# Gate and up projections of a gated FFN by seven block products in place of eight

### What is the reference?

```python
h = _layernorm(x, axis=-1) * (1 + ca) + sa
x = x + ga * attn_ref(h, mask, weight, bias)      # h @ (weight with 32x32 blocks masked).T + bias, 1024x1024
h = _layernorm(x, axis=-1) * (1 + cb) + sb
# gated FFN, D_MODEL = 1024, D_FF = 2752, int32 weights with one scale per row
gate = h @ (gate_w.astype(f32) * gate_s).T
up   = h @ (up_w.astype(f32) * up_s).T
x = x + gb * ((silu(gate) * up) @ (down_w.astype(f32) * down_s).T)
```

### What was edited?

Gate and up together are one product of a 2 x 2 block matrix of weights (rows: gate, up; columns: the two halves of the contraction) with a 2 x 2 block matrix of the activations (rows: the two halves of the contraction; columns: two tiles of tokens, B11, B21 of one and B12, B22 of the other). The kernel now forms it with seven block products and the sums that Winograd's form of Strassen's scheme asks for.

- Activations: for each pair of tiles, seven combinations (B11, B21, T1, B22, T3, T2, T4), each split into hi and lo. GpSimd makes the sums, ScalarE the high parts, VectorE the low parts, within the first stage. They stay in SBUF for 1024 tokens at a time (`bc`, two halves); two of the pairs pass through HBM.
- Weights: three loaded early, the others streamed through two staging buffers and four slots (`wc`). GpSimd makes S1 to S4 from the pair of a chunk (`pair_sums`). Each chunk serves two groups, one for each half of the tokens (`GROUPS`, 42 of them). The last half chunk stays an ordinary product (80 matmuls in all, 64 before).
- A group is seven products of 8 matmuls (4 contraction chunks x hi and lo). Partial sums are copied out of a running PSUM bank (`snap1` to `snap3`) and added by VectorE.
- The product silu(gate) * up goes to HBM (`h2_d`) as hi and lo, and the down weights too (`wd_d`); the down projection is a last stage over 16 tiles, with the same number of matmuls as before (1376) and four pairs of PSUM banks in place of two.
- The loads of the modulation row for the last gate move from after the first stage into its tiles 4 and 6. The hardware loops are unrolled.

```diff
+            def sums(r):                                      # GpSimd, once for two tiles
...
+                pool.tensor_tensor(t3, b22, b12, ALU.subtract).then_inc(sums_ready, 1)
+                pool.wait_ge(sums_ready, 4 * n + 1)
+                pool.tensor_tensor(b12, b12, b11, ALU.subtract).then_inc(sums_ready, 1)
+                pool.wait_ge(sums_ready, 4 * n + 2)
+                pool.tensor_tensor(t2, b22, b12, ALU.subtract).then_inc(sums_ready, 1)
...
+                pool.tensor_tensor(b21, b21, t2, ALU.subtract).then_inc(sums_ready, 1)
...
+            def pair_sums(c):                                 # GpSimd, once for a chunk
+                w = wc[c % NWC]
+                pool.wait_ge(unit_cast, UNITS.index(("gu", c, 1)) + 1)
+                pool.tensor_tensor(w[:, S1], w[:, S3], w[:, A22], ALU.add).then_inc(pool_sum, 1)
+                pool.wait_ge(pool_sum, 3 * c + 1)
+                pool.tensor_tensor(w[:, S2], w[:, S1], w[:, A11], ALU.subtract).then_inc(pool_sum, 1)
+                pool.tensor_tensor(w[:, S3], w[:, A11], w[:, S3], ALU.subtract).then_inc(pool_sum, 1)
+                pool.wait_ge(pool_sum, 3 * c + 3)
+                pool.tensor_tensor(w[:, S4], w[:, A12], w[:, S2], ALU.subtract).then_inc(pair_ready, 1)
...
-            def gate_up(b, n, c, k):
-                pe.wait_ge(ht_loaded, 16 * BT * b + 16 * BT)
-                pe.wait_ge(pair_free, NT + n - 1)
-                for g in range(2):
-                    for kc in range(KT):
                         for s in range(2):
-                            last = pe.matmul(pA[:, 2 * k + g, :], wgu_u[:, 2 * c + g, P * kc:P * (kc + 1)], hT[:, s, kc],
-                                             start=(kc == 0 and s == 0), stop=(kc == KT - 1 and s == 1))
-                last.then_inc(gu_done, 1)
...
+            def product(ps, b, w, terms, first, done):
+                n = len(terms)
+                for i, (m, mv_) in enumerate(terms):
+                    for c in range(KT // 2):
+                        for s in range(2):
+                            begin = first and i == 0 and c == 0 and s == 0
+                            last = pe.matmul(ps, w[:, m, c], bc[b][:, mv_, s, c], start=begin,
+                                             stop=(i == n - 1 and c == KT // 2 - 1 and s == 1), skip_group_check=True)
+                last.then_inc(done, 1)
...
+            for g in range(NG):
...
+                pe.wait_ge(pair_ready, c + 1)
...
+                product(run_bank[k], b, w, [(A11, B11)], True, p1_done)
+                if g:
+                    third(g - 1)                              # waits for up2_ready, then (S4, B22) into five_bank
+                if g >= 2:
+                    pe.wait_ge(up1_ready, g - 1)
+                product(one_bank[k], b, w, [(A12, B21)], True, p2_done)
+                pe.wait_ge(snap1_ready, g + 1)
+                product(run_bank[k], b, w, [(S2, T2)], False, p6_done)
...
+                product(five_bank[k], b, w, [(S1, T1)], True, p5_done)
...
+                pe.wait_ge(snap2_ready, g + 1)
+                product(run_bank[k], b, w, [(S3, T3)], False, p7_done)
+                pe.wait_ge(gate1_ready, g + 1)
+                product(one_bank[k], b, w, [(A22, T4)], True, p4_done)
...
+            for g in range(NG + 1):                           # VectorE
...
+                if g:
+                    lo_of(g - 1, 0)
...
+                    hi_plus(gate[1], five_bank[(g - 1) % 2], snap2).then_inc(gate2_ready, 1)
+                if g < NG:
...
+                    hi_plus(gate[0], one_bank[k], snap1).then_inc(gate1_ready, 1)
+                if g:
+                    times(g - 1, 1)
+                    lo_of(g - 1, 1)
+                if g < NG:
...                                                            # transposes of the gate and up units of this group
+                    hi_plus(up[1], five_bank[k], snap3).then_inc(up2_ready, 1)
...
+                    hi_plus(up[0], one_bank[k], snap3).then_inc(up1_ready, 1)
+                    times(g, 0)
...                                                            # transpose of a unit of the down weights
```

More of the change, by code:

```diff
@@ L62, in adaln_kernel @@
     CF = FT // FC
-    UNITS_AFTER = (1, 2, 1, 2)
-    FIRST_DN = 3
-    SMALL = 208
     LO = 2048.0
     W_MAX = 128.0
+    SMALL = 208
+    LAST = NT - 1
+    NBLK = 2
+    NJ = 4
+    NC = 7
+    HE = NC * 2 * H
+    B11, B21, T1, B22, T3, T2, T4 = range(NC)
+    A11, A12, S3, A22, S1, S2, S4 = range(NC)
     x_v = data.rearrange("o (n p) d -> (o n) p d", p=P)
@@ L131, in adaln_kernel, with combos @@
[L131 to L138, removed]
+        def combos(o):
+            return at(o, 2 * HE, F16).rearrange("p (m s e) -> p m s e", m=NC, s=2)
+        SLOT_B = NC * H * 2
+        O_BC0 = 0
+        O_WC = O_BC0 + NJ * 2 * HE
+        O_STG = O_WC + 3 * SLOT_B
@@ new lines, in adaln_kernel @@
+        O_TRN = O_STG + 2 * 4 * D
+        O_GBS = O_TRN + 4 * D
+        O_X = O_GBS + 4 * D
+        O_STAGE = O_X + 3 * 2 * HE
+        O_R2 = O_STAGE + 2 * HE
+        assert 4 * KT * D + 2 * 4 * D <= 3 * 2 * HE
+        bc = [at(ob, NJ * 2 * HE, F16).rearrange("p (j m s c t) -> p m s c j t", j=NJ, m=NC, s=2, c=NJ)
+              for ob in (O_BC0, O_X)]
+        bc0 = [combos(O_BC0 + 2 * HE * j) for j in range(NJ)]
+        PLACE = [0, 1, 3, 2]
+        bc1 = [combos(O_X + 2 * HE * PLACE[j]) for j in range(NJ)]
@@ new lines, in adaln_kernel @@
+        stage = bc1[2]
+        stg = [at(O_STG + 4 * D * k, 4 * D, I32) for k in range(2)]
+        gbs = at(O_GBS, 4 * D)
+        o = O_X
+        wT = at(o, 4 * KT * D).rearrange("p (c n) -> p c n", c=KT)
+        o += 4 * KT * D
+        hT1 = [at(o + 4 * D * k, 4 * D).rearrange("p (c t) -> p c t", c=KT) for k in range(2)]
+        o = O_R2
+        O_XT = o
+        xt = [at(o + 4 * D * k, 4 * D) for k in range(2)]
+        o += 2 * 4 * D
+        O_XG = o
+        xg = [at(o + 4 * D * k, 4 * D) for k in range(2)]
@@ new lines, in adaln_kernel @@
+        o += 2 * 4 * D
+        O_X1 = o
+        x1 = [at(o + 4 * D * k, 4 * D) for k in range(2)]
+        o += 2 * 4 * D
+        O_Z1 = o
+        z1, z2 = at(o, 4 * D), at(o + 4 * D, 4 * D)
+        o += 2 * 4 * D
+        O_HF = o
+        hf = [at(o + 4 * D * k, 4 * D) for k in range(2)]
+        o += 2 * 4 * D
+        tb = at(o, 4 * D)
+        o += 4 * D
+        O_GA = o
+        ga, gab = at(o, 4 * D), at(o + 4 * D, 4 * D)
+        o += 2 * 4 * D
+        dcast = at(o, 2 * D, F16)
+        o += 2 * D
@@ new lines, in adaln_kernel @@
+        tail_silu = at(o, 4 * H)
+        o += 4 * H
+        tail_out = at(o, 2 * H, F16)
+        trn_a = at(O_TRN, 4 * D, I32)
+        wc = [at(ow, SLOT_B, F16).rearrange("p (m c f) -> p m c f", m=NC, c=NJ)
+              for ow in (O_WC, O_WC + SLOT_B, O_WC + 2 * SLOT_B, O_X1)]
+        snap1, snap2, snap3 = (at(O_XT + 4 * H * k, 4 * H) for k in range(3))
+        gate = [at(O_XG + 4 * H * k, 4 * H) for k in range(2)]
+        up = [at(O_XG + 4 * H * (2 + k), 4 * H) for k in range(2)]
+        h2o = [[at(O_GA + 4 * H * (2 * k + half), 4 * H, F16).rearrange("p (j s t) -> p s j t", j=NJ, s=2)
+                for half in range(2)] for k in range(2)]
@@ new lines, in adaln_kernel @@
+        trn_b = at(O_Z1, 4 * D, I32)
+        gb_sign = at(O_HF, 4 * D)
+        down_s_row = at(O_HF + 4 * D, 4 * D)
+        wd = at(0, 2 * (FT + 1) * D, F16).rearrange("p (c d) -> p c d", c=FT + 1)
+        HB = 2 * (2 * FT + 1) * P
+        NH = 3
+        h2i = [at(oh, HB, F16).rearrange("p (c t) -> p c t", t=P) for oh in (2 * (FT + 1) * D, O_X, O_X + HB)]
+        assert 2 * (FT + 1) * D + HB <= O_WC
+        io = [at(O_X + 2 * HB + 4 * H * k, 4 * H) for k in range(4)]
+        tmp = at(O_X + 2 * HB + 4 * 4 * H, 4 * H)
@@ L141, in adaln_kernel @@
         NM = 3
[L142 to L156, removed]
+        wst = [at(4 * QE * k, 4 * QE) for k in range(2)]
+        mst = [at(4 * QE * (2 + k), 4 * QE, I32) for k in range(2)]
+        o = 4 * 4 * QE
+        mp = [at(o + 4 * PIECE * k, 4 * PIECE) for k in range(NM)]
+        mp.append(at(o - 4 * PIECE, 4 * PIECE))
+        mp.append(at(O_WC, 4 * PIECE))
+        o += NM * 4 * PIECE
+        acc_a = at(o, 4 * D)
+        blk1 = at(o + 4 * D, 4 * P)
+        o += 4 * D + 4 * P
+        msum = [at(o + 4 * QB * KT * q, 4 * QB * KT) for q in range(NQ)]
+        assert o + 4 * QB * KT * NQ <= O_GBS
+        acc = [acc_a, hf[0], acc_a, hf[0], acc_a, gbs]
         used = [0]
@@ L200, in adaln_kernel @@
         down_s_loaded = sem("down_s_loaded")
-        piece_loaded = [sem(f"piece_loaded{k}") for k in range(NM + 3)]
+        piece_loaded = [sem(f"piece_loaded{k}") for k in range(NM + 2)]
         dve_summed = sem("dve_summed")
@@ L267, in adaln_kernel @@
[L267 to L276, removed]
+        SK = 3
+        GROUPS = [(c, b) for b in range(2) for c in range(SK)]
+        GROUPS += [(c, b) for c in range(SK, FT - SK) for b in range(2)]
```

(243 more changed lines are left out.)

837 lines of the change are left out of this document (393 added, 444 removed).

### Where does the old version spend its time?

How to read it: one execution, slowest core, us unless ns; L and a number is a source line. 1 busy time by engine, 2 the same in 40 slices (tenths; PEclk the granted TensorE clock), 3 DMA queues, 4 the chain that set the end, 5 groups by cost and what they waited for, 6 DMA issues and landing times.

```text
span 1267.0 us, 16256 instructions
## 1 busy us (share of the span) xinstructions
PE 1173.0 (93%) x4976; PEld 549.5 (43%) x4976; DVE 507.8 (40%) x645; ACT 330.3 (26%) x589; POOL 164.7 (13%) x170
## 2 busy tenths in 40 slices
PE   0476788999989999999999999999999999999998
PEld 0333443455444444444444444444444444444443
DVE  5769977866666444222222222122222222122222
ACT  2203257766643333200121210011121002111100
POOL 4415434544430000000000000000000000000000
PEclk9987899999999999999999999999999999999999
DMA  9998157887792333411000021100002110000010
GB/s 318 202 344 231 34 156 210 241 219 202 183 327 64 101 101 87 133 58 57 1 0 0 0 83 50 56 11 0 0 0 83 50 49 17 0 0 0 16 50 33
DMA packets 88549, 119.31 MB, mean 94 GB/s; under 512 B 17105, under 2 KB 59601, under 8 KB 88529
## 3 DMA queue, kind: packets, MB, share of 16 engines
q1 hardware_dynamic: 78112, 101.74, 28.5%
q0 software_dynamic: 4608, 16.78, 3.5%
q10 hardware_dynamic: 5808, 0.55, 0.4%
HBM read 93.87 MB, written 25.17 MB: 94 GB/s over the span
## 4 chain that ended last, share of the span: by engine, by line
PE 79%; DVE 10%; DMA 4%; issue 2%; SPq 2%; ACT 1%; DVEq 1%; POOL 1%; POOLq 0%; ACTq 0%
PE pA L865 43%; PE pB L883 23%; PE pA L785 10%; DVE wgu L992 2%; DMA wgu<-in_L_attn_weight 2%; PE pB L775 1%; DVE work L992 1%; DVE gbs L992 1%; DMA work<-in_L_wmod 1%; SPq L377 1%; DMA wgu<-in_L_wmod 1%; SPq L384 1%; PE pA L873 1%; DVE work L962 1%; DVE wgu L990 1%
## 5 line engine op out<-in xcount | busy, mean ns | idle before, releaser
L865 PE MATMUL pA<-work,wgu 128*128 128x512 f16 x2688 | 581.3, 379 | 4.8 <-DVE work L1137 2.9
L865 PEld LDWEIGHTS pA<-work,wgu 128*128 (+1 forms) x2688 | 262.8, 98 | 322.5 <-issue 6.3
L883 PE MATMUL pB<-work 128*128 128x512 f16 x1344 | 295.3, 379 | 1.2 <-DVE work L1137 1.2
L785 PE MATMUL pA<-work 128*128 128x512 f32 x512 | 232.5, 611 | 20.6 <-ACT work L624 11.1
L883 PEld LDWEIGHTS pB<-work 128*128 x1344 | 131.5, 98 | 159.9 <-issue 1.7
L1133 DVE SCALAR_TENSOR_TENSOR pA<-pA,small,work 128x512 f32<-128x512 f32 x84 | 63.7, 759 | 322.8 <-ACT work L700 322.8
L785 PEld LDWEIGHTS pA<-work 128*128 128x128 f32 x512 | 98.8, 197 | 139.1 <-issue 116.3
L700 ACT ACTIVATE work<-pA,small 128x512 f32<-128x512 f32 x84 | 57.6, 685 | 312.6 <-PE pA L865 312.5
L624 ACT ACTIVATE work<-pB,small 128x128 f32<-128x128 f32 x256 | 93.1, 481 | 141.7 <-PE pB L775 69.4
L1164 DVE SCALAR_TENSOR_TENSOR work<-pB,work 128x512 f32<-128x512 f32 x32 | 22.1, 692 | 225.1 <-ACT work L728 225.1
L1137 DVE SCALAR_TENSOR_TENSOR work<-work,pA 128x512 f32 (+1 forms) x84 | 57.7, 687 | 83.0 <-ACT work L702 83.0
(11 more groups left out here) (98 smaller groups left out, 458.6 us busy)
## 6 DMA issues: line engine op xcount, KB each, us to landing
wgu<-in_L_wmod SPq DMA_DIRECT2D x10, 2048.0 KB, 15.3
work<-in_L_ffn_gate_w SPq DMA_DIRECT2D x84, 128.0 KB, 5.2
work<-in_L_ffn_up_w SPq DMA_DIRECT2D x84, 128.0 KB, 5.2
work<-in_L_ffn_down_w SPq DMA_DIRECT2D x96, 112.0 KB, 2.4
work<-in_L_attn_data SPq DMA_DIRECT2D x16, 512.0 KB, 5.2
x_scratch<-work POOLq DMA_DIRECT2D x16, 512.0 KB, 5.2
h_scratch<-work POOLq DMA_DIRECT2D x16, 512.0 KB, 3.9
work<-h_scratch SPq DMA_DIRECT2D x16, 512.0 KB, 5.3
```

Source lines behind the costliest of these rows:

```text
L785: last = pe.matmul(pA[:, 2 * t.par + h, :], hT1[t.par][:, c, :], wT[:, c, h * H:(h + 1) * H], start=(c == 0), stop=(c == KT - 1))
L865: last = pe.matmul(pA[:, 2 * k + g, :], wgu_u[:, 2 * c + g, P * kc:P * (kc + 1)], hT[:, s, kc], start=(kc == 0 and s == 0), stop=(kc == KT ...
L883: pe.matmul(pB[:, 2 * k + s, :], h2[:, s, c, bass.ds(P * ts, P)], wd[:, c, k * H:(k + 1) * H], start=(c == 0), stop=(c == FT - 1 and s == 1))
```

### How fast was the old version?

| | |
|---|---|
| time, median of 3 runs (lowest to highest) | 1269.39 us (1269.1 to 1271.07) |
| span of the profiled execution | 1267.0 us |
| busy: TensorE / weight load | 1173.0 us (93%) / 549.5 us (43%) |
| busy: VectorE / ScalarE / GpSimd | 507.8 us / 330.3 us / 164.7 us |
| HBM read / written | 93.87 MB / 25.17 MB |
| chain that ended last, by engine | PE 79%, DVE 10%, DMA 4% |
| by line, gate and up / down / attention matmuls | 43% / 23% / 10% |
| first and last start of the gate and up matmuls | 362.4 us / 1183.6 us |

### What happened to the run time?

Run time went down by 3.9%.

The changed kernel takes 1220.31 us (median, 1218.98 to 1223.82) beside 1270.23 us for the kernel before on the same chip: ratio 0.9612, 95% interval 0.9596 to 0.9628. It is faster by 3.9%, some 17 us short of the 1203 us that were forecast. The profiled execution spans 1222.0 us, 45.0 us less than the one before; it was the slowest of the four of the changed kernel (1223.82 us).

A forecast was written before the change was run, and what follows sets the result against it. From 362 us on TensorE was taken to bound the kernel, by its number of matmuls. The terms summed as 1269.4 - 69.1 + 3 + 4 - 4 = about 1203 us, range 1188 to 1228.

The forecast's parts named there:

- 320 fewer gate and up matmuls at 0.2158 us, 69.1 us, all on the path: Gate and up stage: matmuls drop from 2752 to 2432, saving 69.1 us, as TensorE bounds the time there.
- The added sums, copies and transposes fit beside a group: Beside a group's 12.1 us: VectorE about 8.2 us, ScalarE about 6.5 us, GpSimd 4.8 us for two groups.
- The strongest rival: Gate and up groups: in-order VectorE, ScalarE and copies exceed 12.1 us; at 13.9 us no gain; slower given 0.06.
- 8 us of idle at the handover from the first stage to the first group, in place of 4: Before the first group: TensorE waits for the last residual and chunk 0's sums, some 8 us, 4 more than before.
- The first stage gives back 4 us as 36 of 43 weight units leave it: First stage: VectorE and ScalarE lose most weight units but gain combinations, which may save some 4 us.
- 3 us of new stalls: Gate and up groups: few TensorE stalls on PSUM bank copies, 3 us added in all.

### Why was the prediction right in its main step and too hopeful at the handover?

The cause of the measured gain, 1270.2 to 1220.3 us, is the smaller number of matmuls in a stage that TensorE alone bounds. The changed kernel forms the gate and up projections in 42 groups of seven products, 8 matmuls each. With one product of every group made twice, so that there are eight again, and all else as changed, the kernel took 1289.6 us (one execution), 21.5 us more than the kernel before beside it. The missing product was worth 69.3 us.

- *320 fewer gate and up matmuls at 0.2158 us, 69.1 us, all on the path.* Right. From the first f16 matmul to the end the kernel took 833.9 us in place of 904.6, 70.7 us less. The start-to-start time of 0.2158 us at full granted clock held for groups of 56 and for the down outputs. By the Trainium skill's page "TensorE: Matmul & The Clock Gate", Part 1, back-to-back matmuls of 512 columns start every 215.7 ns at the full clock; the trace agrees.
- *The added sums, copies and transposes fit beside a group.* Right. VectorE was forecast at 8.2 us a group and measured 7.7, ScalarE at 6.5 and measured 5.8. GpSimd was forecast at 4.8 us for two groups and measured 4.7 for one: the four sums of a chunk took 5.3 us, and its DMA issues (0.77 to 0.93 us each), which had not been counted, most of the rest; it had room for that. TensorE was busy 375 of 375 us in the steady part. The strongest rival, an in-order round of 13.9 us or more, did not happen: groups took 12.09 us.
- *8 us of idle at the handover from the first stage to the first group, in place of 4.* This step failed. The wait ahead of the first group alone was 13.55 us, the first f16 matmul came 13.8 us later after the last attention tile than it had before, and the first 32 matmuls took 8.99 us in place of 7.07, at a granted clock of 0.78. From 362 to 480 us TensorE idled 17.1 us. The 4 us were misread too: ahead of its first f16 matmul the kernel before waited only 1.80 us, and most of the 4.0 us idle from 362 to 480 us was a wait of 2.86 us between its first chunks. I had counted only the last residual and the sums of chunk 0. What stood ahead of them in GpSimd's program, the sums of the activations of tiles 12 and 13 (from 373.44 to 379.6 us), and ahead of the first PSUM copy in ScalarE's program, I had not followed; and the sums of chunk 0 took 7.1 us in place of 4.8. With the sums of chunks 0 and 1 moved into GpSimd's tiles 13 and 14 nothing was gained (ratio 0.9614 in place of 0.9612): TensorE ran two products and waited 13.68 us for ScalarE's copy. With the copy put ahead as well, and the store of the staging buffer earlier, the wait was 6.87 us and the kernel took 1206.2 us.
- *The first stage gives back 4 us as 36 of 43 weight units leave it.* This failed in its sign. Six units were still transposed there, so 37 left it, and yet the last attention tile ended 11.9 us later. Whatever the freed time of VectorE and ScalarE was worth, the new combinations put new waits on the path. 6.5 us came with the wait for the one staging buffer (3.35 us idle, and 3.0 us more for the 16 matmuls behind it): ScalarE's next high part waited for its store, and that store stood behind the residual in GpSimd's program. With the store issued at the head of the tile the kernel took 1211.5 us, 7 us better by the ratios (0.9554 in place of 0.9612), and the stall was gone. The other 5.4 us were read from the trace and not tried; some 3 of them are missing in the five other profiled executions with this part unchanged, and the rest follows a wait of 11.61 us (3.71 before) for ScalarE at tile 4 of the first stage.
- *The sum.* The two failed terms were forecast at 4 - 4 = 0 and measured 25.7 us. Behind the first f16 matmul the kernel did 4.6 us better than the 69.1 - 3 us forecast: in place of 3 us of new stalls there were 1.7 us of waits, 4.7 us of waits that the kernel before had there were gone, and the lower clock behind the handover took 1.9 us; that accounts for 4.1 of them. The terms as measured give 1224 us, which is the profiled execution (1223.8 us), the slowest of four; the median is 3.5 us lower, about what the first stage of that execution had lost on its own. 1220.3 us lies within 1188 to 1228.

An arithmetic cut of nearly the same size was worth less where TensorE was not alone: leaving one contraction chunk of eight out of the kernel before gave 60.2 us in place of 72.5 (one execution). The first of its four blocks, in which VectorE and ScalarE pass the down weights through as well, gave about 6 us in place of 18.1: TensorE waited among the chunks and 4.46 us more ahead of the down projection, whose first 42 matmuls then took 11.92 us in place of 9.24. The change spreads these weights over groups of 12.09 us, one unit in each, and this may be why it got the full price of its matmuls; that reading was not tried by itself.

### What carries over to other kernels?

Where a stage is bound by the number of matmuls, fewer of them pay in full as long as every other engine's round stays below the group's time; compare the two before counting the gain. Then look at the seams: an engine's work runs in program order, so a copy of 0.6 us placed behind work of the former stage held TensorE for 11.8 us here. When a move of one engine's work leaves the time as it was, read which engine the same wait is now put down to; here the wait went from GpSimd (13.55 us) to ScalarE (13.68 us).

### What did the runs show of the hardware that was not expected?

In the 14 us around the wait of 13.55 us the granted clock was 0.53, near the 1.2 GHz level, and the 32 f16 matmuls behind it took 8.99 us in place of 7.07. After a wait of only 3.35 us 16 f32 matmul instructions took 10.03 us in place of 7.03, and in two other executions, after 3.33 and 3.29 us, 8.83 us. After a wait of 2.86 us in the kernel before 32 f16 matmuls took 7.07 us, no more than without it. So some waits cost more than their length. The Trainium skill's page "TensorE: Matmul & The Clock Gate", Part 1, says that the default state is throttled and that activity releases it; the trace agrees.

VectorE and GpSimd instructions ran slower beside each other at the handover. In the timeline of VectorE of the changed kernel the same low part of 128x512 took 0.68 us by itself (first row) and 1.63 us beside GpSimd's sums (second row):

```profile
351.76 0.68 DVE L1144 TENSOR_TENSOR work<-work 128x512 f16<-128x512 f32 x1
...
385.43 1.63 DVE L1144 TENSOR_TENSOR work<-work 128x512 f16<-128x512 f32 x1
```

and GpSimd's sums of 128x512 f16 took 1.15 us alone and 2.22 us beside it:

```profile
382.20 2.22 POOL L646 TENSOR_TENSOR work<-work 128x512 f16<-128x512 f16 x1
...
389.70 1.15 POOL L646 TENSOR_TENSOR work<-work 128x512 f16<-128x512 f16 x1
```

The Trainium skill's page "SBUF — State Buffer", section "Who interferes with whom", says that a VectorE instruction with two SBUF inputs contends with a GpSimd instruction that reads SBUF; both are of this kind, and these rows agree. Not every pair paid alike: a low part of 128x1024 that started with the GpSimd sum of 2.22 us took 1.23 us, as one without GpSimd beside it (at 370.60 us) did.
